# First attention of a decoder layer on one core: products in pairs of steps, maxima 24 units ahead, loads on ACT's queue, loops unrolled

## The diff under test

The four engine programs are unrolled over all 256 steps and 512 units of maxima. PE makes 24 units of maxima before the first step and then two in each step, across group borders, until all are made. Products are made two steps at a time, behind the scores of every even step, from three buffers of exps instead of two. Both halves of the accumulator are copied out by ACT (before: the first by ACT, the second by DVE). The first two groups are loaded through SP, the other 14 through ACT's queue, nine DMAs behind the exps of step 3 of a group. SP keeps the rows of maxima and the stores.

```diff
-        NST = GH * NSTEP
+        NGR = B * NG
+        NSTEPS = NGR * NSTEP
+        PROBS = 3
+        LEAD = 8
...
-        probs = k.sb("probs", [P, 2, GH, CH])
+        probs = k.sb("probs", [P, PROBS, GH, CH])
...
+        HALF = NM // CPB
+        FIRST = HALF + LEAD
...
+        def units(x):
+
+            at = FIRST + 2 * x
+            return range(at, min(at + 2, NGR * NM))
+
+        def load(eng, G):
+
+            slot = G % NG
+            for r, (qp, kp) in enumerate(((0, 0), (0, 1), (1, 0), (1, 1))):
+                for dst, src, part in ((qs, scr["q"], qp), (ks, scr["k"], kp)):
+                    eng.dma_start(dst[r * HD:(r + 1) * HD, slot].bitcast(F32),
+                                  src[part, G * GH * HD:(G + 1) * GH * HD].rearrange("(j d) n -> d j n", j=GH))\
+                        .then_inc(loaded[slot], 16)
+            eng.dma_start(vs[:, slot], scr["v"][G * S:(G + 1) * S].rearrange("(c p) n -> p c n", p=P)).then_inc(loaded[slot], 16)
...
+            load(sp, 0)
+            load(sp, 1)
+            max_row(0, 0)
+            for x in range(NGR * CPB):
+                if x:
+                    store(x - 1)
+                if x + 1 < NGR * CPB:
+                    max_row(*divmod(x + 1, CPB))
+            store(NGR * CPB - 1)
...
         @block.tensor
...
+            def values(t):
+
+                pe.wait_ge(exp_done, GH * (2 * t + 2))
+                x, kc = divmod(2 * t, KC)
+                slot = x // CPB % NG
+                if kc == 0 and x:
+
+                    pe.wait_ge(acc_out, x)
+                for s in (2 * t, 2 * t + 1):
+                    kc = s % KC
+                    for j in range(GH):
+                        last = pe.matmul(pacc[j * AH:(j + 1) * AH], vs[:, slot, kc, j * AH:(j + 1) * AH],
+                                         probs[:, s % PROBS, j], start=(kc == 0), stop=(kc == KC - 1))
+                    last.then_inc(pv_done, 1)
...
+            for x in range(FIRST):
+                maxima(x)
+            for x in range(NSTEPS):
+                G, s = divmod(x, NSTEP)
+                if s % KC == 0:
+                    pe.wait_ge(mrow_in[G % NG][s // KC], 16 * (G // NG) + 16)
+                todo = list(units(x))
                 for j in range(GH):
...
+                    scores(x, j)
+                    if j % 2 == 0 and todo:
+                        maxima(todo.pop(0))
+                if x % 2 == 0 and x:
+                    values(x // 2 - 1)
+            values(NSTEPS // 2 - 1)
 
         @block.scalar
...
+            for x in range(NSTEPS):
+                for j in range(GH):
+                    act.wait_ge(st_ready, GH * x + j + 1)
+                    if j == 0 and x >= PROBS:
+
+                        act.wait_ge(pv_done, x - PROBS + 1)
+                    act.activation(probs[:, x % PROBS, j], pst[:, (GH * x + j) % RING], ACT.Exp, scale=HD ** -0.5).then_inc(exp_done, 1)
+                if x % KC == 0 and x:
+                    copy_out(x // KC - 1)
+                if x % NSTEP == 3 and x // NSTEP + 2 < NGR:
+                    if x // NSTEP + 2 >= NG:
+
+                        act.wait_ge(pv_done, NSTEP * (x // NSTEP + 3 - NG))
+                    load(act, x // NSTEP + 2)
+            copy_out(NGR * CPB - 1)
...
         @block.vector
...
+            for x in range(NGR * NM):
+                maxima(x)
```

More of the change, by code:

```diff
@@ L412, in attend_narrow @@
         st_ready, exp_done, pv_done = (k.sem(n) for n in ("st_ready", "exp_done", "pv_done"))
-        acc_act, acc_dve = k.sem("acc_act"), k.sem("acc_dve")
+        acc_out = k.sem("acc_out")
         LOADS = 9
-        PV0 = NSTEP * (NG - 1) + 2
         mx_list = [(hq, j, i) for hq in range(CPB) for j in range(GH) for i in range(NT)]
         NM = len(mx_list)
+        HALF = NM // CPB
+        FIRST = HALF + LEAD
         PIECE = KH * D
@@ L424, in attend_narrow, with max_row @@
         block = stack.enter_context(nc.Block())
-        def last_use(n):
-            return n - RING if n >= RING else max(m for m in range(NST) if m % RING == n) - NST
+        def units(x):
[9 more added lines that the diff above has]
+            eng.dma_start(vs[:, slot], scr["v"][G * S:(G + 1) * S].rearrange("(c p) n -> p c n", p=P)).then_inc(loaded[slot], 16)
         @block.sync
         def _(sp):
[L432 to L443, removed]
+            def max_row(G, hq):
+                slot = G % NG
                 sp.wait_ge(m_ready, CPB * G + hq + 1)
@@ L451, in max_row, with store @@
                              scr["m"][hq:hq + 1].rearrange("o (j n) -> o j n", j=GH)).then_inc(mrow_in[slot][hq], 16)
-                sp.wait_ge(mrow_in[slot][hq], 16 * uses + 16)
+                sp.wait_ge(mrow_in[slot][hq], 16 * (G // NG) + 16)
                 sp.sem_inc(row_moved, 1)
[L456 to L472, removed]
-            for qh in range(CPB):
[L475 to L487, removed]
+            def store(x):
+                G, qh = divmod(x, CPB)
+                sp.wait_ge(acc_out, x + 1)
+                sp.dma_start(scr["craw"][G * P:(G + 1) * P, qh * CH:(qh + 1) * CH], ev[:, qh]).then_inc(ev_out[qh], 16)
+            load(sp, 0)
[7 more added lines that the diff above has]
+            store(NGR * CPB - 1)
+            for qh in range(CPB):
+                sp.wait_ge(ev_out[qh], 16 * NGR)
         @block.gpsimd
@@ L530, in _, with maxima @@
         def _(pe):
-            def maxima(G, slot, uses, n, kh):
+            def maxima(x):
+                G, n = divmod(x, NM)
+                slot = G % NG
                 hq, j, i = mx_list[n]
-                if n == 0 and kh == 0:
+                if n == 0:
                     pe.wait_ge(filled, 2 * slot + 1)
                     pe.wait_ge(filled_first, 1)
-                    pe.wait_ge(loaded[slot], 16 * LOADS * uses + 16 * LOADS)
-                if kh == 0:
-                    pe.wait_ge(mx_done, NM * G + n + 1)
+                    pe.wait_ge(loaded[slot], 16 * LOADS * (G // NG + 1))
+                if x >= 2:
+                    pe.wait_ge(mx_done, x - 1)
@@ L541, in maxima @@
                 q0 = (hq * NT + i) * P
[L542 to L552, removed]
-                for j in range(GH):
-                    last = pe.matmul(pacc[j * AH:(j + 1) * AH], vs[:, slot, kc, j * AH:(j + 1) * AH],
-                                     probs[:, s % 2, j], start=(kc == 0), stop=(kc == KC - 1))
-                last.then_inc(pv_done, 1)
@@ L558, in group @@
[L558 to L586, removed]
+                for kh in range(2):
+                    last = pe.matmul(psm[:, x % 2, kh], qs[0:MROW, slot, j, q0:q0 + P], ks[0:MROW, slot, j, kh * CH:(kh + 1) * CH],
+                                     start=True, stop=True)
@@ new lines, in maxima @@
+                last.then_inc(mx_ready, 1)
+            def values(t):
[10 more added lines that the diff above has]
+                    last.then_inc(pv_done, 1)
@@ new lines, in scores @@
+            def scores(x, j):
+                G, s = divmod(x, NSTEP)
+                slot, qh, kc = G % NG, s // KC, s % KC
+                n = GH * x + j
+                if n >= RING:
+                    pe.wait_ge(exp_done, n - RING + 1)
+                pe.matmul(pst[:, n % RING], ks[:, slot, j, kc * P:(kc + 1) * P], qs[:, slot, j, qh * CH:(qh + 1) * CH],
+                          start=True, stop=True).then_inc(st_ready, 1)
+            for x in range(FIRST):
+                maxima(x)
@@ L588, in _ @@
         @block.scalar
         def _(act):
[L590 to L609, removed]
+            def copy_out(x):
+                act.wait_ge(pv_done, KC * (x + 1))
+                if x >= CPB:
+                    act.wait_ge(ev_out[x % CPB], 16 * (x // CPB))
+                act.activation(ev[:, x % CPB], pacc[:], ACT.Copy).then_inc(acc_out, 1)
+            for x in range(NSTEPS):
[10 more added lines that the diff above has]
+                    load(act, x // NSTEP + 2)
@@ L611, in _, with maxima @@
+            copy_out(NGR * CPB - 1)
         @block.vector
         def _(dve):
[L613 to L622, removed]
+            def maxima(x):
+                G, n = divmod(x, NM)
+                hq, j, i = mx_list[n]
+                dve.wait_ge(mx_ready, x + 1)
+                col = j * NT + i
+                dve.tensor_reduce(m1[:, hq, col:col + 1], psm[:, x % 2], AX.XY, ALU.max).then_inc(mx_done, 1)
+                if n % HALF == HALF - 1:
+                    finish(G, hq)
@@ L623, in finish @@
+            def finish(G, hq):
+                dve.wait_ge(mx_done, NM * G + (hq + 1) * HALF)
                 dve.tensor_scalar(mneg[:, 0:GH * NT], m1[:, hq], -1.0, None, ALU.mult).then_inc(m_chain, 1)
@@ L626, in finish @@
                 dve.wait_ge(m_chain, 2 * (CPB * G + hq) + 2)
-                if not first:
+                if G:
                     dve.wait_ge(row_moved, CPB * (G - 1) + hq + 1)
                 dve.tensor_copy(mrows[:, hq], mturn[:]).then_inc(m_ready, 1)
```

(14 more changed lines are left out.)

## The computation

```python
scores = einsum('bhqd,bhkd->bhqk', q, k) / sqrt(HD)
mod = sigmoid(hidden_states @ cg_W + cg_b + (cons_vec @ am_W + am_b))
scores = scores * mod.transpose(0, 2, 1)[..., None]     # folded into q earlier
probs = softmax(scores, axis=-1)
ctx = einsum('bhqk,bhkd->bhqd', probs, v)
```

## Baseline

| | |
|---|---|
| time, median of 3 | 3557.41 us (3555.43 to 3567.9) |
| the profiled execution | 3567.51 us, its span 3565.8 us |
| mean granted clock of TensorE | 0.892 |
| busy over the span | PE 82%, PEld 52%, DVE 56%, ACT 39%, POOL 25% |
| PE busy, 569 to 669 us (two groups) | 99.29 of 100 us, clock 1.00 |
| ACT and DVE busy in the same stretch | 66.97 us and 78.20 us |
| PE busy, 669 to 719 us | 46.12 of 50 us, clock 0.93 |
| score matmuls of this stage, first and last start | 259.5 and 1071.6 us |

### Profiler output for the unedited kernel

One profiled execution on the slowest core, in us unless ns is written; L12 is line 12 of the kernel. 1 busy time (PEld: TensorE's weight loads), 2 busy tenths in 40 slices (PEclk: granted clock), 3 DMA queues, 4 the chain that ended last, 5 costly groups with the idle time before them and its releaser, 6 DMA issues. The chain is left out here.

```text
span 3565.8 us, 48714 instructions
## 1 busy us (share of the span) xinstructions
PE 2928.3 (82%) x14080; PEld 1838.3 (52%) x14081; DVE 2006.7 (56%) x2806; ACT 1402.2 (39%) x2427; POOL 898.1 (25%) x731
## 2 busy tenths in 40 slices
PE   8959999999997999767999967568885476888894
PEld 6835445454443444345444435456663456777783
DVE  5567877777745566544656546445554742222246
ACT  2306666666672334332333333223332211323234
POOL 4565600000002333324333333530000143000015
PEclk9959999999997999878899988779987788989897
DMA  7899954543404443157433423466653232223323
GB/s 244 295 260 258 258 107 58 73 64 59 59 13 89 92 95 83 48 178 241 96 73 73 95 94 132 145 98 91 85 87 80 62 126 99 79 74 114 110 85 115
DMA packets 250041, 408.53 MB, mean 115 GB/s; under 512 B 33007, under 2 KB 151895, under 8 KB 248599
## 3 DMA queue, kind: packets, MB, share of 16 engines
q1 hardware_dynamic: 205623, 314.96, 37.8%
q0 software_dynamic: 20160, 69.22, 5.6%
q10 hardware_dynamic: 24096, 22.29, 2.0%
HBM read 231.39 MB, written 174.98 MB: 114 GB/s over the span
## 5 line engine op out<-in xcount | busy, mean ns | idle before, releaser
L618 DVE TENSOR_REDUCE an_m<-an_psm 128x1 f32<-128x1024 f32 x512 | 604.8, 1220 | 191.6 <-PE an_psm L542 190.1
L598 ACT ACTIVATE an_probs<-an_pst 128x512 f32<-128x512 f32 x1024 | 533.5, 604 | 255.7 <-PE an_pst L569 255.3
L542 PE MATMUL an_psm<-an_ks,an_qs 127*128 127x512 f32 x1024 | 368.4, 444 | 39.0 <-DMA an_vs<-scr_v 31.7
L569 PE MATMUL an_pst<-an_qs,an_ks 128*128 128x512 f32 x1024 | 338.6, 409 | 10.7 <-issue 6.2
L542 PEld LDWEIGHTS an_psm<-an_ks,an_qs 127*128 127x128 f32 x1024 | 180.7, 198 | 272.8 <-issue 172.6
L554 PE MATMUL an_pacc<-an_probs,an_vs 128*32 128x512 f32 x2048 | 272.8, 605 | 11.3 <-ACT an_probs L598 11.0
L569 PEld LDWEIGHTS an_pst<-an_qs,an_ks 128*128 128x128 f32 x1024 | 193.7, 190 | 122.5 <-ACT an_probs L598 69.4
L902 ACT ACTIVATE mc_probs<-mc_pst 128x512 f32<-128x512 f32 x256 | 145.6, 596 | 251.0 <-PE mc_pst L857 249.9
L902 ACT ACTIVATE ca_probs<-ca_pst 128x512 f32<-128x512 f32 x256 | 145.7, 596 | 248.6 <-PE ca_pst L857 248.0
L857 PE MATMUL ca_pst<-ca_qs,ca_ks 128*128 128x512 f32 x512 | 172.1, 437 | 27.2 <-DMA ca_qs<-scr_cm 23.9
L2480 POOL DMA_INDIRECT ex_got<-scr_ys,x_slot x64 | 63.3, 989 | 514.0 <-DMA scr_ys<-ex_yrow 469.4
(11 more groups left out here) (426 smaller groups left out, 6153.2 us busy)
## 6 DMA issues: line engine op xcount, KB each, us to landing
ew_w<-scr_ws SPq DMA_DIRECT2D x10, 3072.0 KB, 10.3
scr_ws<-an_wpair POOLq DMA_DIRECT2D x27, 1024.0 KB, 5.7
an_qs<-scr_q SPq DMA_DIRECT2D x64, 256.0 KB, 11.6
an_ks<-scr_k SPq DMA_DIRECT2D x64, 256.0 KB, 13.3
ac_qs<-scr_xq SPq DMA_DIRECT2D x64, 256.0 KB, 7.6
ca_qs<-scr_cq SPq DMA_DIRECT2D x24, 512.0 KB, 8.4
ca_ks<-scr_ck SPq DMA_DIRECT2D x24, 512.0 KB, 10.2
mc_qs<-scr_mq SPq DMA_DIRECT2D x24, 512.0 KB, 8.6
```

Source lines behind the costliest of these rows:

```text
L542: last = pe.matmul(psm[:, n % 2, kh], qs[0:MROW, slot, j, q0:q0 + P], ks[0:MROW, slot, j, kh * CH:(kh + 1) * CH], start=True, stop=True)
L569: pe.matmul(pst[:, n % RING], ks[:, g, j, kc * P:(kc + 1) * P], qs[:, g, j, qh * CH:(qh + 1) * CH], start=True, stop=True).then_inc(st_rea ...
L598: act.activation(probs[:, s % 2, j], pst[:, (GH * s + j) % RING], ACT.Exp, scale=HD ** -0.5).then_inc(exp_done, 1)
L618: dve.tensor_reduce(m1[:, hq, col:col + 1], psm[:, n % 2], AX.XY, ALU.max).then_inc(mx_done, 1)
```

## A guess before measuring

The prediction took PE to set the pace of the changed stage, at 3.09 us a step. Gains of 66 us against costs of 42 and 14 us gave −10 us, 3547 us, 8 in 10 between 3492 and 3592 us.

## Timing with the edit

Slower: a run takes 3.9% more time than it did.

The kernel after takes 3697.68 us (median of 8 runs, 3692.22 to 3704.85), the kernel before 3559.67 us (8 runs): the ratio is 1.0387, with a 95% interval of 1.037 to 1.0404. The change costs 138 us.

What follows compares the result with a forecast made beforehand.

Steps and rivals of the forecast that it cites:

- PE sets the pace, 3.09 us a step: In the changed stage, PE was taken as the limit: a step of 3.09 us, ACT idling 1.03 us of it.
- The product of two steps in a row gives back 0.13 us a step, 32 us: In the changed stage, pairing products saves a switch each way and a wait: 244 × 0.13 = 32 us gained.
- No loop turns, 25 us: At group borders, unrolling ends idle PE (3.19 us in one turn) and slow matmuls after it: 25 us gained.
- an earlier start, 9 us: Ahead of the first step, eight fewer units of maxima at 1.27 us each, less later cost: 9 us gained.
- ACT's issues cost 3.0 us of idle PE a group, +42 us: In 14 groups, nine load issues on ACT delay the next exp; PE stands some 3.0 us each: +42 us.
- the clock +14 us: After part of the 14 pauses of PE the clock should fall, 1 us each: +14 us.
- The row of maxima, four steps ahead, should still come in time: In the changed stage, the row of maxima, four steps (12 us) ahead, arrives in time; no cost in the sum.
- the likeliest case: For the whole kernel, the main sum: −66 + 42 + 14 = −10 us, 3547 us.
- The way to the slow side: Clock falls after all 14 pauses, 3 us each: +18 us; with early rows late by a few microseconds, 3580 us.
- The way to the fast side: In the changed stage, ACT's queue takes the loads without holding up the exps: near 3495 us.

## Review

### Why the prediction was wrong

**The main cause.** The change brings two things together that were apart. The 2.5 MB of loads for the group after next go out just before the row of maxima is sent through DRAM, and the row is now needed four steps (12 us) after it is sent instead of eight. Behind the loads the row takes about 20 us, and PE waits for it in each of 14 groups, 3.3 to 7.5 us. With the lead alone put back to what it was, the kernel took 3605.5 us: by the ratios to the kernel before (1.0387 and 1.0111) that takes back 98 of the 138 us. With only the loads moved four steps later it took 3610.42 us, 99 us back. Either one ends the collision. The lead put back also sends the row 7 us ahead of the loads, where its first hop took 2.8 us, so that run does not show what more time alone would do.

**The second cause.** The loads on ACT's queue hold up the exps. With the lead put back, moving the loads from ACT to SP, behind the row, took the kernel from 3605.5 to 3546.2 us on one chip: 59 us. So the 138 us split into +98 us for the row, +59 us for ACT's issues and −20 us for what the change does gain (the last kernel's ratio of 0.9945); as differences of one chain of kernels they add up by themselves. The traces bear out the sizes: the last score matmul of this stage starts at 1071.6 us in the kernel before, at 1209.3 us in the kernel after, at 1113.0 us with the lead put back and at 1050.3 us with the loads on SP as well.

**"PE sets the pace, 3.09 us a step."** Right, for the half groups without loads: there the kernel after runs PE without idle time, 24.66 us for eight steps, 3.08 us a step.

**"The product of two steps in a row gives back 0.13 us a step, 32 us."** Wrong, in a term of the sum: it gave 0.01 us a step. The paired products took 1.85 us instead of 2.00, but the four units of maxima of two steps now come in one burst of score and maxima matmuls, and VectorE's reductions, 1.18 us apart, held up two of them. The prediction named this burst and sized it too small. With each reduction halved, in the kernel with the loads on SP behind the row, a pair of steps fell from 6.17 to 5.87 us and the kernel by 35 us. In a step of the kernel before VectorE idled 0.74 us, waiting for PE, so it held nothing up there.

**"No loop turns, 25 us; an earlier start, 9 us."** The first was worth 18 us at most: with the maxima 32 units ahead and the loads on SP behind the row the start gains only 2 us (first scores near 257 us instead of 259), and 20 us are gained in all. The earlier start is real (251 us instead of 259), but it is paid for with the short lead: with the loads on SP behind the row and the short lead kept, PE still waited 34 us in the first four groups, and the kernel only matched the one before, at a ratio of 1.0009. There a store behind the loads also held SP's queue for up to 12.5 us.

**"ACT's issues cost 3.0 us of idle PE a group, +42 us, and the clock +14 us."** Right, where the row is out of the way: 2.92 us of idle PE or somewhat more in each of 14 groups, and 59 us measured for 56 us forecast. PE's waits for exps fell from 48.3 to 2.0 us when the loads left ACT, which leaves about 13 us for the clock and the rest. The clock fell behind most of the pauses and not behind all, as forecast. As the kernel stands, with the short lead, this cost is hidden in the wait for the row.

**"The row of maxima, four steps ahead, should still come in time."** This is the step that failed, and it decides the result: it was given no price in the likeliest case and a few microseconds in the worst. The 12 us of lead were set against nothing, though the trace of the kernel before had a price for such a row. In the stretch where GpSimd moves weights too, a row sent 8 us behind the last of nine loads looked like this:

```profile
336.70 5.79 SPq L448 DMA_DIRECT2D scr_m<-an_mrows  x4
354.50 0.61 SPq L450 DMA_DIRECT2D an_qs<-scr_m  x1
```

Its first hop alone took 17.8 us. PE did not wait for it, since it was needed eight steps (25 us) after it was sent. In the kernel after, with loads but without the weights, the first hop took 14.65 us and PE waited in every group with loads, 77.0 us in all with its few other waits for a row. The Trainium skill, page "DMA: Bandwidth & Descriptors", section "Issuing engines are not separate DMA queues", says that DMAs started by different engines run on the same 16 DMA engines and interleave. This trace agrees: loads on ACT's queue delayed a row on SP's queue from 2.89 to 14.65 us. The same page of the Trainium skill, section "Queues, rings and completion order", says that a DMA's semaphore write lands only after every earlier write of that DMA engine, across its queues; the 14.65 us fit that, but no run here separates it from plain sharing.

**The range.** The forecast was 3547 us, 8 in 10 between 3492 and 3592 us; the kernel took 3698 us. The way to the slow side named late rows, but at a few microseconds in all and only early ones, which gave 3580 us. The way to the fast side, near 3495 us, was that ACT takes the loads without holding up the exps. Taking ACT out of the loads would not have saved the change as it stands: with the loads on SP at the old moment, ahead of the row, the kernel took 3776.62 us. PE's two waits lie one behind the other on the way to the same row, so ending the first only lengthens the second.

### What to carry to other kernels

When a buffer's lead is shortened, set the lead in microseconds against the landing time of its transfer under the load traffic that runs beside it, not against its time on an idle queue (here 14.65 us against 2.89 us for the first of two hops), and look whether the new moment puts it right behind a burst of loads. Issue bulk loads behind the small latency-bound transfer, from an engine that computes nothing, and check every wait that a burst of work packs closer together: the paired products took 0.15 us less in a pair of steps, and the waits for VectorE took nearly all of it back. Behind bulk loads in the same queue even a store's issue can stand (12.54 us here), and with it the small transfer behind it.

### What was not expected of the hardware

- Four writes of 2 KB on SP's queue, issued 1.9 us after the first of nine loads on ACT's queue, were acknowledged after 14.65 us instead of 2.89 us. Behind the nine loads in SP's own queue, and issued 4.1 us after their first, it was 18.3 us (614.16 to 632.42 us). In these two groups a queue of its own helped by 3.6 us.
- Nine DMA issues on ACT start 0.36 to 0.48 us apart, and ACT idles 3.61 us between two exps, in which PE stands for 2.92 us.
- Pauses of PE of the same length had different sequels. In the kernel after, the granted clock in the 6 us behind the pause for the exp was 1.00 (2.4 GHz) in 3 of 14 groups and 0.53 to 0.72, so in part 1.2 GHz, in the other 11. A pause of 2.92 us that ended at 644.79 us was followed by 1.00, one of 2.93 us that ended at 706.15 us by 0.54.
